# ScalarE copies G ahead of the exponential and of the contexts

### What is the reference?

```python
# 1. pooling over windows of 8 samples: 375 samples -> 47 tokens
scores = einsum('bwkf,of->bwko', xp, w) + b
h = sum(xp * softmax(scores, axis=2), axis=2)
# 2. attention, 8 heads of rank 32, on xn = layernorm(h)
q = einsum('btd,hrd->bhtr', xn, Q)
k = einsum('bud,hrd->bhur', xn, K)
attn = softmax(einsum('bhtr,bhur->bhtu', q, k) / sqrt(64))
h = h + einsum('bhtd,hde->bte', einsum('bhtu,bud->bhtd', attn, xn), VO)
# 3. layernorm, H = gelu(x @ W1 + b1); the best of 8 experts by
#    softmax(H @ Wg + bg) gives prob * (H @ Wd[e] + bd[e]), added to h
```

### Which lines change?

From iteration 3 on ScalarE copies G of step i+1 directly behind P, before the exponential, the square and the contexts. Iterations 0 to 2 keep their order. The waits of each instruction stay what they were.

```diff
             for i in range(NSTEP + 1):
                 if live(i - 3):
                     evac_t(i - 3)
+                if live(i + 1) and i >= 3:
+                    evac_g(i + 1)
                 if live(i - 1):
                     exp(i - 1)
...
                     spread(VAR_AT[i])
                 if live(i - 3):
                     evac_c(i - 3)
-                if live(i + 1):
+                if live(i + 1) and i < 3:
                     evac_g(i + 1)
                 if i in VAR_AT:
                     inverse_root(VAR_AT[i])
```

### What did one profiled run look like?

One profiled execution on the slowest core, in us unless ns is written; L12 is line 12 of the kernel. 1 busy time (PEld: TensorE's weight loads), 2 busy tenths in 40 slices (PEclk: granted clock), 3 DMA queues, 4 the chain that ended last, 5 costly groups with the idle time before them and its releaser, 6 DMA issues.

```text
span 192.3 us, 4502 instructions
## 1 busy us (share of the span) xinstructions
PE 168.2 (87%) x1790; PEld 112.3 (58%) x1790; DVE 141.3 (74%) x248; ACT 99.1 (52%) x170; POOL 77.7 (40%) x73
## 2 busy tenths in 40 slices
PE   7799889759689999799899988999999999999910
PEld 4353234336467778568678766687666657667600
DVE  2437876867788985899579777467759969979970
ACT  2013115527467975668798797663645474631000
POOL 7602502506786636628947914232123032133000
PEclk9999999979999999999999999999999999999995
DMA  1999930072450043001100000000000000000000
GB/s 23 322 365 377 331 72 0 12 187 56 120 164 2 5 118 86 3 0 23 23 0 3 2 3 5 0 3 0 3 21 15 5 18 14 13 17 19 6 21 19
DMA packets 17619, 11.91 MB, mean 62 GB/s; under 512 B 11291, under 2 KB 17595, under 8 KB 17598
## 3 DMA queue, kind: packets, MB, share of 16 engines
q1 hardware_dynamic: 16062, 11.30, 20.1%
q10 hardware_dynamic: 1536, 0.33, 0.8%
HBM read 10.22 MB, written 0.82 MB: 57 GB/s over the span
## 4 chain that ended last, share of the span: by engine, by line
PE 50%; DVE 22%; DMA 9%; SPq 6%; ACT 4%; issue 4%; POOL 1%; DVEq 0%; ACTq 0%; POOLq 0%
PE bank L985 14%; DMA x_sb<-in_x_dram 7%; SPq L253 5%; PE bank L867 4%; PE bank L890 4%; DVE hT L614 4%; DVE rmax L649 4%; PE bank L879 3%; PE bank L842 3%; PE bank L904 3%; ACT Ex L459 3%; PE bank L819 3%; DVE Ex L651 3%; DVE ysel L754 3%; PE bank L854 2%
## 5 line engine op out<-in xcount | busy, mean ns | idle before, releaser
L371 POOL TENSOR_TENSOR Ex<-Ex,rrec 128x752 f32<-128x752 f32 x16 | 23.2, 1452 | 30.9 <-DVE rrec L661 30.9
L414 POOL TENSOR_TENSOR h_fine<-x_sb,h_coarse 128x752 fp32r<-128x752 f32 x8 | 14.4, 1798 | 42.0 <-ACT h_coarse L487 42.0
L985 PE MATMUL bank<-wd_coarse,h_coarse 128*128 128x512 f32 x48 | 22.6, 471 | 0.1
L751 DVE TENSOR_TENSOR x_sb<-bank,gate 128x512 f32<-128x512 f32 x24 | 16.5, 686 | 7.5 <-PE bank L986 7.3
L659 DVE TENSOR_REDUCE rsum<-Ex 128x16 f32<-128x752 f32 x16 | 14.9, 933 | 7.9 <-ACT Ex L459 7.7
L985 PE MATMUL bank<-wd_coarse,h_fine 128*128 128x512 f32 x48 | 18.9, 395 | 0.0
L985 PE MATMUL bank<-wd_fine,h_coarse 128*128 128x512 f32 x48 | 18.9, 394 | 0.0
L454 ACT COPY GXall<-bank 128x504 f32<-128x504 f32 x32 | 17.0, 587 | 3.3 <-PE bank L842 3.3
L867 PE MATMUL bank<-ident,Ex 128*128 128x128 f32 x128 | 17.4, 279 | 1.4 <-ACT C L471 1.4
L459 ACT ACTIVATE Ex<-Ex 128x752 f32<-128x752 f32 x16 | 13.4, 836 | 10.0 <-DVE Ex L651 10.0
L754 DVE TENSOR_REDUCE ysel<-x_sb 128x64 f32<-128x512 f32 x24 | 16.5, 686 | 0.8
(11 more groups left out here) (106 smaller groups left out, 312.0 us busy)
## 6 DMA issues: line engine op xcount, KB each, us to landing
x_sb<-in_x_dram SPq DMA_DIRECT2D x8, 750.0 KB, 11.7
wb<-wrows SPq DMA_DIRECT2D x16, 188.0 KB, 3.5
out_dram<-osb SPq DMA_DIRECT2D x48, 11.8 KB
XQ<-XQ SPq DMA_DIRECT2D x6, 94.0 KB, 2.3
wd_sb<-in_L_ffn_Wd_dram SPq DMA_DIRECT2D x2, 256.0 KB
k_sb<-in_L_attn_K_dram ACTq DMA_DIRECT2D x2, 64.0 KB, 5.0
VOg<-in_L_attn_VO_dram ACTq DMA_DIRECT2D x4, 32.0 KB, 6.6
w_sb<-in_L_ffn_W_dram SPq DMA_DIRECT2D x2, 64.0 KB
```

Of the source, the lines that this page charges most:

```text
L371: pool.tensor_tensor(v, v, rrec[k % 2][:, :].unsqueeze(2).to_broadcast([P, 16, NW]), ALU.mult).then_inc(s_pn, 1)
L985: mm(psY[j], h[t % 2][:, c, t0:t0 + P], w[:, c, :], start=(c == 0 and i == 0), stop=False)
```

### How fast was the old version?

| what | value |
|---|---|
| the profiled execution | 194.07 us, span 192.3 us |
| share of the span busy: PE, DVE, ACT, POOL | 87%, 74%, 52%, 40% |
| busy from 85 to 112 us (27.00 us): PE, ACT, DVE, POOL | 26.11, 22.85, 21.82, 20.66 us |
| copy of the contexts starts in iteration 3 | 52.91 us |
| the same in iterations 6 to 10 | 68.19, 72.98, 78.91, 84.55, 89.35 us |
| the same in iterations 11 to 15 | 94.76, 99.73, 104.89, 109.86, 114.59 us |
| on PE in the chain: transposes of X; centring; variance product | 0.22; 0.63; 0.83 us |

### What was expected?

TensorE's back-to-back chain was taken to bound the kernel, with ScalarE joining it after the change. The loop's terms summed to some 73 us against 61.7, up to +11, taken as +9: 204.5 us, range 199.5 to 209.

### What happened to the run time?

Run time went up by 7.3%.

The change makes the kernel slower. It takes 209.13 us, the median of 11 runs (206.74 to 212.67), and the kernel before 194.58 us in 10 runs beside it (192.51 to 196.73). The ratio is 1.073, with a 95% interval of 1.0669 to 1.0791. That is some 14 us. The median lies 4.6 us above the forecast of 204.5 us and 0.13 us above the upper end of its range.

A forecast was written before the change was run, and what follows sets the result against it.

The forecast's parts named there:

- ScalarE's 2.55 us behind the contexts: ScalarE, after the contexts end: G about 0.95, exponential 0.75, contexts' copy 0.79 us; that copy ended 0.86 us after them before.
- a loop of 5.5 us: Plain step, contexts to contexts: 2.55 + 0.05 + transposes 1.02 + X 0.22 + G 0.84 + contexts 0.81 us.
- 0.63 us of centring: TensorE's centring product in steps with a layer norm: it lies in the loop and lengthens it by 0.63 us.
- about 1.3 us for the late square: Layer-norm steps: variance product (0.83 us) waits for the square behind the exponential, pushing the output product out; counted three times.
- the deduction for transfers: Loop steps 8, 9 and 11: swap and weight transfers already holding them may absorb part, so +11 became +9 us.
- The sum: Loop of twelve steps: 1.7, 11 x 5.5, 2.5, three times 1.3 and about 4.4: some 73 us against 61.7.
- the 1.7 us for the first delayed copy: Start of the loop: the first delayed copy of the contexts adds 1.7 us to the sum.
- The other side: Waits fall into transfer and VectorE gaps, G is ready 2.5 us sooner: about 196 us; within 2% had chance 0.07.

### Why was the prediction right, and where its sum was off?

**The main cause.** G of a later step goes into the ring slot that the contexts of an earlier step still read, so its copy waits for them. Put ahead of the exponential, that wait on an in-order ScalarE delays both the exponential and the copy of the contexts. TensorE's next transposes overwrite the banks that this copy reads. Before, the copy ended 0.86 us after the contexts, while TensorE was still at scores and output product; in the kernel after it ended 2.5 us after them and the chain of waits went through ScalarE in the plain steps: 5.61 us each. The loop of twelve steps went from 61.68 to 73.88 us, and the time from 194.58 to 209.13 us, ratio 1.073. With a fifth ring slot, so that G does not wait, the same order cost 1.034. With the exponential and the square put back ahead of G it cost 1.009. So the place of G's copy matters little by itself; what it holds up is the cost.

The Trainium skill says in "PSUM — Partial Sum Buffer", section "Engine vs sequencer instructions", that ScalarE's queue is strictly first in, first out. The trace agrees: in one step the exponential's input was ready at 92.50 us, and it started at 94.52 us, behind the copy of G that had waited until 93.57 us. VectorE's row sum waits 27.0 us for the exponential against 7.9 before.

**Right: direction and mechanism of the plain step.** The prediction said that ScalarE's 2.55 us behind the contexts exceed the 1.44 us of scores and output product, and close a loop of 5.5 us. It measured 5.61. In the chain the contexts count 0.86 us instead of 0.81, as no product follows them at once, and the transposes 1.06 instead of 1.02, as they start after a wait; the gap ahead of the transposes is 0.14 us instead of 0.05, and ScalarE's three instructions take 2.50 instead of 2.55. Over eleven steps the 0.11 us are 1.2 us. When another instruction of the exponential's size held the copy of the contexts back, with the real exponential early, the plain step was 5.61 us again and the time 201.31 us against 193.23.

The page "ScalarE: Activation LUTs" of the Trainium skill, section "What ACT_TABLE_LOAD costs", gives 186 ns and 0.833 ns for each element of a row for an activation whose scale and bias are constants: an estimate of 812 ns for the exponential's 752 elements. The trace has 0.83 to 0.84 us. The copy of the contexts, with as many elements, took 0.79 us.

**Right in kind, slightly small: the steps with a layer norm.** It put 0.63 us of centring and about 1.3 us for the late square on them. Measured against the plain 5.61 us, the step into such an iteration has 1.03 us more (6.64; centring 0.63 and square 0.40) and the one out of it 0.89 us (6.50). That is 1.92 us against 1.93, but the 0.40 us falls four times and not three.

**Missed: the late exponential costs by itself.** The prediction followed only the copy of the contexts. The exponential feeds the row sum, behind which VectorE takes the window sum that the centring product needs. In the kernel after this adds 0.49 us to two steps (7.13 against 6.64), only 1 us, since the other path is nearly as long. But it is a second cause: with the contexts copied at once and the exponential (and the square) behind them, the kernel took 202.85 us against 193.23, ratio 1.050. TensorE's waits for the square were 2.7 us there, so the exponential is worth some 7 us of the 9.6, an estimate. With G ahead of the contexts and the exponential behind their copy, two plain steps fell to 4.89 us, but the time was 211.06 us, no better than the change.

**Wrong: the deduction for transfers.** The sum gave +11 us, and 2 were taken off because swap and weight transfers hold up some steps already. These waits were in the measured 61.7 us from which the sum subtracted, and the 5.5 us steps had none, so they were counted twice. Only one step gained from them (5.93 to 5.61 us). The sum as written, with 5.61 for 5.5 (1.2 us), the two window-sum waits (1.0) and the fourth square (0.4), gives 11 + 2.6 = 13.6 us, against some 14 measured. It was forecast as 9 us, so the 2 us deducted and these 2.6 us are what it fell short by. The 204.5 us lay 4.6 us below the median. The profile cannot check the 1.7 us for the first delayed copy: that copy starts 5.15 us later, 2.89 of them ahead of the change's first effect, and the other 2.26 lie where the granted clock was 0.79 (50.6 to 58.1 us), before 1.00.

**The other side.** It had been said that the waits might fall into gaps of VectorE and the transfers, and that an earlier G helps. In the trace before TensorE has no wait for the copy of G in the loop, so nothing was to be had there; with G alone ahead of the contexts the kernel took 195.54 us against 193.45, and the steps summed to 61.50 us against 61.68.

### What carries over to other kernels?

Before moving an instruction forward on an in-order engine, look at what it waits for, not only at what it takes: everything behind it now waits for that too. Then follow each held instruction to its own reader: here the late copy of the contexts alone cost 8.1 us, and the late exponential some 7 us with that copy in time, so mending one leaves the other. When summing a loop from rows, do not discount waits that the measured total already holds.

### What was not expected of the hardware?

The clock differed between kernels that do the same work. With the square moved ahead of G in the kernel after, all four runs had a granted clock of 0.935 to 0.945, where the kernel after had 0.938 to 0.980 and the kernel before mostly 0.96 to 0.98. In its profile the granted clock was 0.50 from 58 to 62 us, and eight transposes took 1.94 us there instead of 1.06. What in the order of the work brings it about was not found. It hid a gain: at 0.935 the kernel took 210.51 to 211.76 us, and the kernel after at 0.938 some 212.7 us, so a time is best set beside another at a like clock.

A gain inside a loop can end at a transfer. With the square ahead of G, the step out of one layer norm was 0.89 us shorter and the next one 0.77 us longer (11.99 us from iteration 9 to 11, against 12.11). In that next step the transposes of X started 3.07 us after the first of the transfers that swap their halves was issued (101.95 to 105.02 us); in a kernel whose profile names the transfer as the releaser it was 3.06 us.
